# A 16-image vision block on one core: a group's first gradients made by accumulating transfers

## What was changed

For pair 0 of groups 1 to 3, gx and gy are made by `carried_sums` as for the other pairs. VectorE writes the parts (`next_parts`, eight operations on 128x768) after the means of the previous group's normalisation, ScalarE writes negated rows there (`next_rows`, `next_rows_end`), and the energies for the selection are fetched after those transfers into gx. The first four image rows of a group are loaded when pair 1 of the group before has its gradients, the others when they were before. The attention's steps in pair 0 and pair 1 move to later slots, with one new slot in the middle of stage 2 (`HALF_2`). Some tiles change their place.

```diff
+HALF_2 = 25
...
         def front(i, f):
-            if i < PAIRS - 2:
-                room = zT.rearrange("p t b n -> p (t b n)")[:, f * CH * W:(f + 1) * CH * W]
-            elif f == 0:
+            if i == 0 and f == 0:
+                return others[:, :, :, :].rearrange("p f c w -> p (f c w)")[:, 0:CH * W].rearrange("p (c w) -> p c w", c=CH)
+            if i == 0:
+                return tmp[1][6]
+            if i < PAIRS - 1:
+                return token_rows(f)
+            if f == 0:
                 room = onehot[:, :, :].rearrange("p r n -> p (r n)")[:, 0:CH * W]
             else:
                 room = h9[:, ROWS - CH:ROWS, :].rearrange("p r w -> p (r w)")
             return room.rearrange("p (c w) -> p c w", c=CH)
+        def token_rows(f):
+            room = zT.rearrange("p t b n -> p (t b n)")[:, f * CH * W:(f + 1) * CH * W]
+            return room.rearrange("p (c w) -> p c w", c=CH)
+        def gy_sum(i, f):
+            return token_rows(f) if i == 0 else tmp[f][5]
...
         def load_images(queue, g):
             for b in range(GB):
-                load_rows(queue, g, b, 0, ROWS, img_in)
+                load_rows(queue, g, b, 4, ROWS, img_in)
                 load_rows(queue, g, b, ROWS, ROWS + 2, img_in)
...
                 if first:
                     sp.wait_ge(stencil_psum, 2 * ROWS - 3)
                 elif not last:
+                    sp.wait_ge(mags, g * (2 * PAIRS) + 4)
+                if not last:
+                    for b in range(GB):
+                        load_rows(sp, g + 1, b, 0, 4, img_head)
+                if not first and not last:
                     sp.wait_ge(mags, g * (2 * PAIRS) + 2 * PAIRS)
                 if not last:
                     load_images(sp, g + 1)
...
                 sp.wait_ge(e_ready, g + 1)
+                if not last:
+                    for f in range(2):
+                        sp.wait_ge(gx_sums[f], g * (PAIRS * GX_SUMS) + GX_SUMS)
                 sp.dma_start(topk[:, 0, 0:1], ec_dram.to_broadcast([GB, 1])).then_inc(erow_in, 16)
...
             def carried_sums(g, i):
-                pairs_done = (g - 1) * (PAIRS - 1) + i - 1
+                pairs_done = (g - 1) * PAIRS + i
...
-                    pool.dma_start(tmp[f][5], nrows[:, f], accum_op=ALU.add).then_inc(gy_sums[f], 16)
+                    pool.dma_start(gy_sum(i, f), nrows[:, f], accum_op=ALU.add).then_inc(gy_sums[f], 16)
...
             for g in range(GROUPS):
+                if g > 0:
+                    carried_sums(g, 0)
                 for row in range(ROWS):
...
                     u(stt(ml, short(q), 1.0 / GRID, ml, ALU.mult, ALU.mult))
+                slot(HALF_2)
                 for f in F:
...
+            def next_parts(g):
+                dve.wait_ge(img_head, g * HEAD_IN)
+                for f in range(2):
+                    negative_edge_row(edge[:, f], f).then_inc(first_edges, 1)
+                for f in range(2):
+                    edge_row(gy_sum(0, f), f + 2).then_inc(carried, 1)
+                gradient_parts(0)
+            def gradient_parts(i):
+                back_parts(i)
+                front_parts(i)
+            def back_parts(i):
+                for f in range(2):
+                    stt(tmp[f][1], px(2 * i + f + 1, 0), 2.0, px(2 * i + f, 2), ALU.mult, ALU.subtract).then_inc(backs_out, 1)
+            def front_parts(i):
+                for f in range(2):
+                    stt(front(i, f), px(2 * i + f + 1, 2), -2.0, px(2 * i + f, 0), ALU.mult, ALU.add).then_inc(fronts_out, 1)
             def magnitude_rows(g, i, slot):
...
                     if i < PAIRS - 1:
                         if k == 3:
+                            if i == 0:
+                                dve.wait_ge(img_in, g * IMG_IN + IMG_IN)
...
-                if i == 0:
-                    for f in F:
-                        u(negative_edge_row(edge[:, 2 + f], f + 2))
-                    for f in F:
-                        gy = tmp[f][1]
-                        u(tt(gy, px(f, 2), edge[:, 2 + f], ALU.add))
-                    for f in F:
-                        gy = tmp[f][1]
-                        u(tt(gy, gy, edge[:, f], ALU.subtract))
-                    for f in F:
-                        gy = tmp[f][1]
-                        u.row(f)
-                        tt(gy, gy, px(f + 2, 2), ALU.subtract).then_inc(gy_ready, 1)
-                if i == 0:
-                    slot(-2)
-                    for f in F:
-                        u(stt(tmp[f][0], px(f + 1, 2), 2.0, px(f, 0), ALU.mult, ALU.subtract))
-                    for f in F:
-                        u(stt(tmp[f][2], px(f + 1, 0), -2.0, px(f, 2), ALU.mult, ALU.add))
-                    slot(-1)
-                    for f in F:
-                        u(tt(tmp[f][2], tmp[f][2], px(f + 2, 0), ALU.subtract))
-                    for f in F:
-                        u(tt(tmp[f][0], tmp[f][0], tmp[f][2], ALU.add))
-                    for f in F:
-                        u.row(f)
-                        tt(tmp[f][0], tmp[f][0], px(f + 2, 2), ALU.add).then_inc(gx_ready, 1)
-                else:
-                    slot(-2)
-                    slot(-1)
-                in_x, in_y = (0, 1) if i == 0 else (1, 5)
-                hypotenuse(u, n2, i, with_carry, [t[in_x] for t in tmp], [t[in_y] for t in tmp])
+                slot(-2)
+                slot(-1)
+                hypotenuse(u, n2, i, with_carry, [tmp[f][1] for f in F], [gy_sum(i, f) for f in F])
...
-            def first_rows(step, g):
-                dve.wait_ge(img_in, g * IMG_IN + IMG_IN)
-                for f in range(2):
-                    step(negative_edge_row(edge[:, f], f))
-                settle()
             def slots_0(step, g):
                 def slot(k):
-                    if k == -2:
-                        select(step, g)
-                    if k == -1:
-                        slots_to_onehots(step, g)
-                    if k == 0: selected_tokens(step, g)
-                    if k == 1: queries(step, g, 0)
-                    if k == 2: score_maxima(step, g, 0)
-                    if k == 3:
+                    if k == -2: select(step, g)
+                    if k == 1: slots_to_onehots(step, g)
+                    if k == 2: selected_tokens(step, g)
+                    if k == HALF_2: queries(step, g, 0)
+                    if k == 3: score_maxima(step, g, 0)
+                    if k == 4:
                         shares(step, g, 0)
                         queries(step, g, 1)
-                    if k == 5: score_maxima(step, g, 1)
-                    if k == 6: own_heads(step, g, 0)
-                    if k == 7:
+                    if k == 6: score_maxima(step, g, 1)
+                    if k == 7: own_heads(step, g, 0)
+                    if k == 8:
                         context(step, g, 0)
                         shares(step, g, 1)
                         queries(step, g, 2)
-                    if k == 8: dve.wait_ge(h_saved, g + 1)
+                        dve.wait_ge(h_saved, g + 1)
                 return slot
             def slots_1(step, g):
                 def slot(k):
-                    if k == -2: score_maxima(step, g, 2)
-                    if k == -1: own_heads(step, g, 1)
                     if k == 1:
+                        score_maxima(step, g, 2)
+                        own_heads(step, g, 1)
+                    if k == 2:
                         context(step, g, 1)
                         shares(step, g, 2)
                         queries(step, g, 3)
-                    if k == 2: score_maxima(step, g, 3)
-                    if k == 3: own_heads(step, g, 2)
+                    if k == 3:
+                        score_maxima(step, g, 3)
+                        own_heads(step, g, 2)
...
             norm_mean(norm_step, ROW9, 0)
+            next_parts(1)
             norm_variance(norm_step, ROW9, 1)
...
-                first_rows(norm_step, g)
                 magnitude_rows(g, 0, slots_0(step, gl))
                 magnitude_rows(g, 1, slots_1(step, gl))
                 magnitude_rows(g, 2, slots_2(step, gl))
                 magnitude_rows(g, 3, lambda k: None)
-                ffn_quantize(step, gl, range(GB), lambda: norm_mean(norm_step, ROWS, g),
+                def between():
+                    norm_mean(norm_step, ROWS, g)
+                    if g < GROUPS - 1:
+                        next_parts(g + 1)
+                ffn_quantize(step, gl, range(GB), between,
                              lambda: norm_variance(norm_step, ROWS, g * 2 + 1))
...
+            def negate(rows):
+                for f in range(2):
+                    s.activation(nrows[:, f], img[:, :, rows + f, 2:2 + W], ACT.Copy, scale=-1.0).then_inc(neg_rows, 1)
+            def negate_edges(g, i):
+                for f in range(2):
+                    act.wait_ge(carried, ((g - 1) * PAIRS + i) * 2 + f + 1)
```

(155 more changed lines are left out.)

## The computation

```python
h = jnp.sum(jnp.hypot(dwconv(x, kx), dwconv(x, ky)), axis=1)   # x is (16, 3, 256, 256)
h = concat(cls_tok, h)                                         # 257 tokens of 256
y = layernorm(h)
_, idx = top_k(norm(y), 27)                                    # the selected tokens
q = y[idx] @ Wq.T + bq; k = y @ Wk.T + bk; v = y @ Wv.T + bv   # 16 heads of 16
res = broadcast(mean(y)); res[idx] = softmax(q k / 4) v @ Wo.T + bo
h = h + res
h = h + ffn(layernorm(h))       # 8-bit codes, ternary weights, depthwise conv over tokens, silu
```

## Baseline

| | before |
|---|---|
| median of three runs | 1516.29 us (1515.9 to 1517.93) |
| the profiled execution | 1519.31 us, its span 1517.5 us |
| VectorE (DVE) busy | 1320.9 us, 87% |
| TensorE (PE) busy | 815.9 us, 54% |
| ScalarE (ACT) busy | 728.9 us, 48% |
| GpSimd (POOL) busy | 166.2 us, 11% |
| mean DMA rate | 51 GB/s |

### One profiled run, no edit

One profiled execution on the slowest core, in us unless ns is written; L12 is line 12 of the kernel. 1 busy time (PEld: TensorE's weight loads), 2 busy tenths in 40 slices (PEclk: granted clock), 3 DMA queues, 4 the chain that ended last, 5 costly groups with the idle time before them and its releaser, 6 DMA issues.

```text
span 1517.5 us, 11197 instructions
## 1 busy us (share of the span) xinstructions
PE 815.9 (54%) x3334; PEld 645.1 (43%) x3334; DVE 1320.9 (87%) x2024; ACT 728.9 (48%) x1300; POOL 166.2 (11%) x208
## 2 busy tenths in 40 slices
PE   3564200457548743457647842556547842696644
PEld 1332100345437632446536732445436642585523
DVE  7999998898999999998999989998999999423576
ACT  2222333156386744156476744256476743332662
POOL 0000000013213000012313000012303000000000
PEclk8886655667669866567579866567679866877876
DMA  8000600017437510126528510126528010100001
GB/s 205 1 14 15 118 1 0 1 25 114 81 59 128 116 42 0 29 39 101 92 46 134 111 42 1 29 40 99 98 41 132 7 42 0 28 1 1 0 0 28
DMA packets 46380, 78.13 MB, mean 51 GB/s; under 512 B 7490, under 2 KB 31730, under 8 KB 44658
## 3 DMA queue, kind: packets, MB, share of 16 engines
q0 software_dynamic: 33408, 50.34, 20.4%
q1 hardware_dynamic: 12338, 26.31, 7.5%
q10 hardware_dynamic: 576, 0.79, 0.2%
HBM read 22.84 MB, written 4.25 MB: 18 GB/s over the span
## 4 chain that ended last, share of the span: by engine, by line
DVE 45%; ACT 12%; DMA 10%; PE 10%; issue 7%; POOL 0%; SPq 0%; DVEq 0%; ACTq 0%
DVE arena L562 16%; DVE arena L565 14%; DMA arena<-nrows_mem 3%; DMA arena<-img 3%; ACT arena L1374 2%; PE psum L1715 2%; PE psum L1809 2%; DMA arena<-h 2%; DMA arena<-zT 2%; ACT arena L1247 2%; DVE red L578 1%; ACT arena L1512 1%; DVE arena L951 1%; DVE arena L1049 1%; DVE out L565 1%
## 5 line engine op out<-in xcount | busy, mean ns | idle before, releaser
L562 DVE TENSOR_TENSOR arena<-arena 128x768 f32<-128x768 f32 (+2 forms) x519 | 477.4, 975 | 26.3 <-ACT arena L1289 22.5
L565 DVE SCALAR_TENSOR_TENSOR arena<-arena 128x768 f32<-128x768 f32 (+2 forms) x224 | 202.2, 956 | 0.1
L1727 PE MATMUL psum<-zT,w1q 128*128 128x257 f32 x512 | 142.2, 414 | 19.4 <-DVE gpad L946 14.8
L1727 PEld LDWEIGHTS psum<-zT,w1q 128*128 128x128 f32 x512 | 105.4, 208 | 42.9 <-DVE gpad L946 19.9
L1831 PE MATMUL psum<-arena 128*128 128x257 f32 x128 | 55.9, 612 | 71.6 <-ACT arena L1490 53.3
L538 POOL DMA_DIRECT2D h<-others x60 | 52.4, 873 | 375.2 <-DVE others L565 286.1
L1715 PE MATMUL psum<-gpad,win 128*128 128x257 f32 x288 | 77.1, 406 | 26.1 <-ACT gpad L1388 26.1
L1326 ACT ACTIVATE arena<-arena 128x768 f32<-128x768 int16 x32 | 27.0, 843 | 124.2 <-DVE arena L565 123.5
L565 DVE SCALAR_TENSOR_TENSOR arena<-img 128x768 f32<-128x768 f32 x74 | 67.7, 954 | 9.0 <-DMA img<-x 8.7
L1715 PE MATMUL psum<-gpad,onehotT 128*128 128x257 f32 x216 | 58.0, 413 | 31.0 <-ACT gpad L1388 31.0
L1247 ACT ACTIVATE arena<-arena 128x256 f32<-128x256 f32 x65 | 23.3, 409 | 106.6 <-DVE arena L565 68.3
(11 more groups left out here) (235 smaller groups left out, 2121.6 us busy)
## 6 DMA issues: line engine op xcount, KB each, us to landing
arena<-nrows_mem POOLq DMA_DIRECT2D x36, 384.0 KB, 7.2
arena<-img POOLq DMA_DIRECT2D x36, 384.0 KB, 7.6
img<-x SPq DMA_DIRECT2D x36, 258.0 KB, 7.5
h<-others POOLq DMA_DIRECT2D x60, 128.0 KB, 2.7
arena<-arena POOLq DMA_DIRECT2D x18, 384.0 KB, 8.8
arena<-zT POOLq DMA_DIRECT2D x12, 384.0 KB, 8.4
out<-out SPq DMA_DIRECT2D x16, 256.0 KB
img<-x SPq DMA_DIRECT2D x48, 64.5 KB, 7.0
```

Of the source, the lines that this page charges most:

```text
L562: return v.tensor_tensor(o, a, b, op)
L565: return v.scalar_tensor_tensor(out=o, in0=a, scalar=s, in1=b, op0=op0, op1=op1)
L1727: ins = mm((A0, A1, B0, B1)[i % 4][:, 0:S], w1q[:, k, t * P:(t + 1) * P], zT[:, k, b, :], start=(k == 0), stop=(k == DT - 1))
```

## Measured

The edit saved 2.7% of the run time.

| | before | after |
|---|---|---|
| median of four runs | 1517.11 us | 1476.08 us (1474.57 to 1476.74) |
| ratio | | 0.9728, 95% interval 0.9711 to 0.9745 |
| the profiled execution | 1519.31 us, span 1517.5 us | 1475.62 us, span 1473.8 us |
| VectorE busy | 1320.9 us | 1289.1 us |
| span less VectorE's busy time | 196.6 us | 184.7 us |

41.0 us faster; forecast were 24, with 1480 as the low end.

What follows compares the result with a forecast made beforehand. VectorE, 87% busy, was taken as the bound; 14.5 us saved less the added parts is net 7.6 a boundary, plus 1.5, less 1, gives 8.1, for three 24 us: 1492 us, 1480 to 1506 in 8 cases of 10.

Steps and rivals of the forecast that it cites:

- the start of a group: Group end to first attention copy: 30.2 us would become about 15.6, saving 14.5 a boundary.
- the price of the parts: Eight VectorE operations added among the normalisation's means: 7.6 us, less about 0.7 of waits they fill.
- the transfers stay hidden: New transfers into gx and gy, about 25 us, should fit in some 45 us from parts to energies.
- The way to a slower kernel that was named: Transfers beside the weights' load end after the energies, selection starts 10 us late per boundary: 1522 us; slower given 0.06.
- the size of pair 1: Start of pair 1: no exponential ahead of its magnitudes; of VectorE's 3.9 us wait, 1.5 taken as gain.
- three boundaries taken as equal: Passages between groups: 8.1 us gained at each, pair 1 and the give-back included, 24 us for three.
- a loss that did not come: Stages 3 and 6: moved steps would crowd there, so 1 us a boundary was given back.

Runs made afterwards that it cites:

- transfers alone: The changed kernel with the attention's steps back in their old slots, pair 0 still getting gx and gy by transfers: 1508.95 us, ratio 0.9949 to before.
- pair 1's slots alone: The kernel before with only the attention's steps of pair 1 moved to their new slots: 1505.23 us, ratio 0.9926.
- the rows loaded later: The changed kernel with a group's first four image rows loaded only when the last pair has its gradients: 1476.38 us, ratio 0.9737 to before.
- slots alone: The kernel before with all moved attention steps and the new stage 2 slot, pair 0's gx and gy still by VectorE: 1501.46 us, ratio 0.9907.

## Review

### Why the prediction was right in its direction and wrong in its size

**The main cause.** The change made the kernel 41.0 us faster (1517.11 to 1476.08), where 24 were forecast. They came from two things that need each other. Transfers took 12 of 20 VectorE operations of 0.87 us from the start of each of three groups (VectorE's busy time fell by 31.8 us), and the attention's steps were moved to places where the round trips through DMA and TensorE are again under other VectorE work. With the transfers and the old steps the kernel took 1508.95 us: the busy time fell by 31.0 us, but 21.1 us came back as idle time, since the wait for the slots after the selection (4.02 us, before 0.56) and the wait for the selected tokens (6.12 us, before 1.84) had lost the operations that covered them. With the moved steps and the old gradients it took 1501.46 us. Against 1515.70 us for before in these comparisons the gains alone are 6.8 and 14.2 us; the rest is the interplay. The forecast had this mechanism, the removed operations and the waits that lose their cover, and failed in the sizes: it took 1.5 us a group for pair 1 where 3.3 to 3.7 came, it multiplied one boundary (the passage from a group to the next) by three, and it gave back 1 us a group for a loss that did not come.

**Right: the start of a group.** In the kernel before, 30.2 us pass from the end of a group to the end of the next group's first copy for the attention. The forecast put 15.6 us in their place, with a wait of about 4 us for ScalarE and of 1.5 for TensorE. The trace, less the operations of `hypot` that now lie in between, has 15.0 us, with 3.06 and 1.80.

**Right by luck: the price of the parts.** Eight operations in the normalisation were put at 6.9 us net: 0.95 us each, less 0.7 us of waits that they would fill. The normalisation of group 2 up to the end of the rest of the feed-forward grew from 55.1 to 62.1 us. But eight operations that start every 0.87 us are 7.0 us by themselves, and at this boundary hardly a wait was filled (VectorE's waits for ScalarE in the two sums of the normalisation were 1.3 us before and 1.2 after). Two small errors cancelled.

**Right: the transfers stay hidden.** The last one into gx is issued at 899.5 us, lands near 909 by the page's median of 8.3 us, and the energies are ready at 928.7. The way to a slower kernel that was named, transfers that end after the energies, did not come up; the image rows were no limit either (1476.38 us with the load put back to the late point).

**Wrong: the size of pair 1.** Of the 3.9 us that VectorE waited at the start of pair 1 behind ScalarE's exponentials, 1.5 were taken as gain, a guess with no row behind it. Nearly all of it was to be had: pair 1 became 3.3 to 3.7 us shorter in each group, 10.3 us in all where 4.5 were counted; moving only these steps in the kernel before gave 10.5 us (1505.23 against 1515.70). The timeline of before could have told it: ScalarE stood idle for 8.31 us just before the exponentials.

**Wrong: three boundaries taken as equal.** The sum was made at the boundary of groups 2 and 3 (7.6 us there before pair 1) and multiplied by three. That one gave 9.2 us and the one before it 8.9; the first gave 13.1. Of the 1.6 us by which the boundary of groups 2 and 3 is over the count, 0.6 are the shorter start, and 0.66 were a wait for ScalarE late in pair 0, which shows in before and not in after:

```profile
1025.80 1.83 DVE L562 TENSOR_TENSOR arena<-arena 128x768 f32<-128x768 f32 x2 [0.66 <-ACT arena L1337]
```

In the first normalisation VectorE waited for ScalarE, which was at the feed-forward's weights until 233.6 us. The eight new operations fill most of that wait, and VectorE waits less for the magnitudes there. The rows, of the first normalisation in before:

```profile
236.42 2.55 DVE L578 TENSOR_REDUCE red<-arena 128x72 f32<-128x2304 f32 x1 [2.61 <-ACT arena L1247]
```

and of after, with the start of its first pair 0:

```profile
242.00 2.55 DVE L605 TENSOR_REDUCE red<-arena 128x72 f32<-128x2304 f32 x1 [0.57 <-ACT arena L1265]
...
290.01 3.57 DVE L589 TENSOR_TENSOR arena<-arena,zT 128x768 f32<-128x768 f32 x4 [1.26 <-ACT arena L1324]
```

2.0 us less of the first wait, and 1.26 us for the magnitudes where group 3 has 3.06: these two are 3.8 us, about what the first boundary gave over that of group 3. Over what was counted the first boundary is 5.5 us, and the other two together are 2.9.

**Wrong: a loss that did not come.** 1 us a group was given back for steps that crowd into stages 3 and 6. No wait of that kind shows in the trace of after: its waits from 866 to 1024 us are 3.6 us for magnitudes, 3.5 for the maxima of the hidden values (3.7 before), 1.8 for the tokens and 1.5 in the roots and squares.

**Not foreseen: the tail.** The last group's attention and feed-forward, where the change touches nothing, became 3.6 us shorter. VectorE's waits for TensorE there sum to 76.8 us in before and 73.3 in after, those for everything else to 32.4 and 32.5, and TensorE's granted clock differs (next but one section). No run changes the clock alone. Against the 24 us: 5.8 for pair 1, 5.5 and 2.9 for the boundaries, 3.0 for the loss, 3.6 for the tail, less 1.4 that pairs 2 and 3 and the maxima grew, is 19.4 us, the difference of the spans' 43.7 to the forecast's sum (three times 8.1, 24.3).

The Trainium skill says in DMA: Bandwidth & Descriptors, section Rules for kernel authors, to issue a transfer early, compute, and wait on its semaphore late, since the fixed setup cost then overlaps. The trace agrees: the slots' round trip costs 4.02 us with nothing after the selection and no wait with eight operations of `hypot` there. The Trainium skill gives in VectorE: DVE Perf Modes, section The TRN2 errata, (N+151)/0.96 ns for an fp32 `tensor_tensor`, 957 ns by estimate for 768 elements; the rows agree for one operation alone (0.95 us), but independent ones start every 0.87 us, and that spacing is what a removed operation is worth here.

### What to carry to other kernels

Operations that leave the bound engine may have been the cover of somebody's round trip: before taking them away, look at which waits stand right behind them, and move the steps that wait in the same change, or most of the gain comes back as idle time (here 31.0 us less work, 6.8 us gained). A step that makes an engine wait can hold up what stands behind it there: ScalarE's exponentials, which waited 8.31 us for VectorE's maxima, held up the magnitudes, and moving these steps of pair 1 alone gained 10.5 us. Such a step belongs behind the work that the bound engine wants next. Sum a change over the boundaries one by one: here the first gave 13.1 us and the other two about 9.

### What was not expected of the hardware

The tail runs the same instructions in all six kernels, yet takes 217.7 to 217.8 us in three of them (before, transfers alone, pair 1's slots alone) and 214.2 to 215.1 in the others (after, the rows loaded later, slots alone). The 15 us that begin 90 us after the start of the last normalisation show it: stretch, its length, busy time of PE, PEld, DVE, ACT and POOL, granted clock, DMA share and GB/s; first of before.

```profile
1328.10:1343.10 15.00, 15.00 (x44) 12.32 (x45) 1.82 (x3) 2.88 (x10) 0.00 (x0) 0.50 0.00 1
```

With the transfers alone:

```profile
1318.40:1333.40 15.00, 15.00 (x44) 12.32 (x45) 1.82 (x3) 2.88 (x10) 0.00 (x0) 0.50 0.00 1
```

With the slots alone:

```profile
1311.10:1326.10 15.00, 15.00 (x59) 12.40 (x60) 2.34 (x6) 3.54 (x12) 0.00 (x0) 0.67 0.00 1
```

After:

```profile
1288.00:1303.00 15.00, 14.24 (x65) 11.78 (x65) 3.23 (x8) 5.03 (x14) 0.00 (x0) 0.77 0.00 1
```

In before TensorE has the lower of its two levels, 1.2 GHz, through the whole stretch and does 44 matrix products; in after it is granted 0.77 on average and does 65. VectorE waits for TensorE in the last group's attention, and these waits are where the tail became shorter. The clock is not higher everywhere in after: in the 20 us that begin 40 us after the start of the last normalisation it is 0.63 in before and 0.50 in after, again first of before:

```profile
1278.10:1298.10 20.00, 7.31 (x32) 5.67 (x32) 18.15 (x62) 6.93 (x17) 0.00 (x0) 0.63 0.22 50
```

After:

```profile
1238.00:1258.00 20.00, 7.33 (x23) 5.53 (x24) 18.14 (x62) 6.46 (x16) 0.00 (x0) 0.50 0.22 50
```

There VectorE is busy for 18.1 us of the 20 in both, so the lower clock cost it nothing there. In the kernel whose image rows come later the 15 us stretch has 0.77 again, and in the one with only pair 1's slots moved 0.50, which speaks against chance from one execution to the next, though each kernel has one trace. What in the stages before sets the clock was not tried and stays open.
